# Reordering two chunk-state operations and two small VectorE operations in a gated delta rule kernel

## What was changed

Four places are touched. `decay_b` is cut into its two halves, and VectorE's `state_scale` and `state(0)` come between them. `rhs(1)` comes before `decay_qk`. `rhs(0)` and `q_norm` move to the later part of the step, on either side of `rhs(3)`. On TensorE, `from_state_k(1)` comes before the projection of Z instead of behind it.

```diff
--- before.py
+++ after.py
@@ -1044,14 +1044,17 @@
             def gram_of(bank_):
                 return bank_[:, :].rearrange("p (c g n) -> p c g n", c=2, g=2)
 
-            def decay_b(p):
-                if real(p):
-                    wait(dve, gram, p + 1)
-                    wait(dve, e_ready, p + 1)
-                    wait(dve, b_lo_ready, p)
-                    nc.vector.tensor_tensor(b32[:, 0:2, :], gram_of(g0)[:, :, 0, :], of(e, p)[:, 0:2, :], ALU.mult)
-                    nc.vector.tensor_tensor(b32[:, 2:4, :], gram_of(g1)[:, :, 0, :], of(e, p)[:, 2:4, :],
-                                            ALU.mult).then_inc(b_raw, 1)
+            def decay_b(i, p):
+
+                if real(p):
+                    if i == 0:
+                        wait(dve, gram, p + 1)
+                        wait(dve, e_ready, p + 1)
+                        wait(dve, b_lo_ready, p)
+                    two = slice(2 * i, 2 * i + 2)
+                    last = nc.vector.tensor_tensor(b32[:, two, :], gram_of((g0, g1)[i])[:, :, 0, :], of(e, p)[:, two, :], ALU.mult)
+                    if i == 1:
+                        last.then_inc(b_raw, 1)
 
             def decay_qk(p):
                 if real(p):
@@ -1211,13 +1214,12 @@
                 convolve(V, 3, a - 1)
                 mask_level(3, a - 2)
                 inverse_norm(a - 1)
-                decay_b(a - 1)
+                decay_b(0, a - 1)
                 state_scale(a - 1)
                 state(0, a - 3)
-                rhs(0, a - 2)
-                q_norm(a - 1)
+                decay_b(1, a - 1)
+                rhs(1, a - 3)
                 decay_qk(a - 1)
-                rhs(1, a - 3)
                 mask_level(4, a - 2)
                 gated(a - 4)
                 out_sums(a - 4)
@@ -1240,7 +1242,9 @@
                 fill(1, a)
                 convolve(K, 3, a)
                 residual(a - 2)
+                rhs(0, a - 2)
                 rhs(3, a - 3)
+                q_norm(a - 1)
                 fill_low(a)
                 fill(2, a)
                 fill(3, a)
@@ -1590,9 +1594,9 @@
                 state_update(0, a - 3)
                 tx_level(3, a - 2)
                 turn_v(a - 1)
+                from_state_k(1, a - 3)
                 project(Z, a - 1)
                 fill(0, a)
-                from_state_k(1, a - 3)
                 z_level(4, a - 2)
                 turn_o(a - 4)
                 solve(1, a - 3)
```

## What the kernel has to compute

```python
qkv = conv(x @ Wqkv)                 # causal, 4 taps, then silu
q, k = l2norm(q) * DK ** -0.5, l2norm(k)
def step(M, inp):                    # M: 128 x 128 state of one head
    q_t, k_t, v_t, b_t, g_t = inp
    M = M * exp(g_t)
    Mk = k_t @ M
    M = M + outer(k_t, (v_t - Mk) * b_t)
    return M, q_t @ M
out = out * rsqrt(mean(out * out) + EPS) * norm_w * silu(z)
y = out.reshape(b, l, VAL_DIM) @ Wout
```

## Baseline

| | |
|---|---|
| median of 3 runs | 2712.16 us (2711.93 to 2714.58) |
| profiled execution, its own time | 2713.0 us |
| its span in the profile | 2711.2 us |
| TensorE busy | 2630.7 us (97%) |
| VectorE busy | 2242.5 us (83%) |
| ScalarE busy | 2246.5 us (83%) |
| GpSimd busy | 2018.6 us (74%) |
| granted TensorE clock, mean | 0.991 |

### One profiled run, no edit

How to read it: one execution, slowest core, us unless ns; L and a number is a source line. 1 busy time by engine, 2 the same in 40 slices (tenths; PEclk the granted TensorE clock), 3 DMA queues, 4 the chain that set the end, 5 groups by cost and what they waited for, 6 DMA issues and landing times.

```text
span 2711.2 us, 71108 instructions
## 1 busy us (share of the span) xinstructions
PE 2630.7 (97%) x23972; PEld 2304.5 (85%) x23972; DVE 2242.5 (83%) x4904; ACT 2246.5 (83%) x7476; POOL 2018.6 (74%) x1823
## 2 busy tenths in 40 slices
PE   5799999999999999999999999999999999998998
PEld 4688888888888888888888888888888888886886
DVE  6788888888888888888888888888888888886453
ACT  4688888888888888888888888888888888887675
POOL 3487787777877777778778777787777877776664
PEclk8999999999999999999999999999999999998999
DMA  6222222222222222223222222222222222320010
GB/s 214 91 96 93 83 103 73 103 95 81 95 85 91 97 80 96 102 72 105 82 93 95 73 102 93 83 96 85 89 104 71 104 85 83 128 75 32 18 46 32
DMA packets 77957, 238.82 MB, mean 88 GB/s; under 512 B 8480, under 2 KB 23712, under 8 KB 61472
## 3 DMA queue, kind: packets, MB, share of 16 engines
q1 hardware_dynamic: 77600, 234.26, 24.4%
HBM read 221.12 MB, written 13.11 MB: 86 GB/s over the span
## 4 chain that ended last, share of the span: by engine, by line
PE 90%; DVE 3%; ACT 3%; issue 2%; POOL 1%; DMA 0%; SPq 0%; DVEq 0%; ACTq 0%; POOLq 0%
PE pj L1337 26%; PE pj L1492 9%; PE tr L1344 9%; PE g L1384 8%; PE st L1446 5%; PE op L1466 4%; PE op L1467 4%; PE st L1476 4%; PE st L1453 3%; PE g L1519 3%; PE bk L1405 2%; PE bk L1416 2%; PE bk L1419 2%; PE pj L1519 1%; PE bk L1436 1%
## 5 line engine op out<-in xcount | busy, mean ns | idle before, releaser
L1002 DVE SCALAR_TENSOR_TENSOR conv<-pj,cw,conv 128x511 f32<-128x511 f32 (+2 forms) x1152 | 846.9, 744 | 50.0 <-ACT conv L688 35.9
L1337 PE MATMUL pj<-xt,w_hi 128*128 128x512 f32 x2048 | 684.6, 416 | 0.0
L494 POOL TENSOR_TENSOR kq<-kq,cum 128x512 f32<-128x512 f32 x256 | 441.8, 1745 | 0.0
L1337 PE MATMUL pj<-xt,w_lo 128*128 128x512 f32 x1024 | 404.5, 395 | 0.0
L523 POOL TENSOR_TENSOR inv<-inv,x 128x512 f32<-128x512 f32 x128 | 148.6, 1161 | 334.3 <-ACT inv L747 334.3
L1337 PEld LDWEIGHTS pj<-xt,w_hi 128*128 128x128 f32 x2048 | 348.6, 190 | 46.1
L688 ACT ACTIVATE conv<-pj,cw 128x512 f32<-128x512 f32 x384 | 266.1, 693 | 119.1 <-PE pj L1337 109.1
L1079 DVE TENSOR_TENSOR y<-bk,mask 128x256 f16<-128x256 f32 x512 | 216.3, 422 | 170.0 <-PE bk L1405 163.7
L530 POOL TENSOR_TENSOR attn<-attn,part 128x512 f32<-128x512 f32 x256 | 327.4, 1279 | 0.0
L707 ACT ACTIVATE squares_out<-tr 128x128 bf16<-128x128 f32 x1024 | 273.6, 299 | 45.9 <-PE tr L1344 45.9
L1492 PE MATMUL pj<-wo,yt 128*128 128x256 f32 x1024 | 284.9, 401 | 1.5 <-DVE yt L1132 1.1
(11 more groups left out here) (265 smaller groups left out, 7884.3 us busy)
## 6 DMA issues: line engine op xcount, KB each, us to landing
xt<-xt_scratch SPq DMA_DIRECT2D x126, 1024.0 KB, 4.8
decay<-decay_scratch SPq DMA_DIRECT2D x128, 256.0 KB, 5.3
cum<-cumdecay_scratch SPq DMA_DIRECT2D x128, 256.0 KB, 5.5
w_raw<-in_w_heads SPq DMA_DIRECT2D x16, 512.0 KB, 6.9
xt_scratch<-xt SPq DMA_DIRECT2D x8, 512.0 KB, 3.8
x_in<-in_x SPq DMA_DIRECT2D x8, 512.0 KB, 4.1
out<-kq SPq DMA_DIRECT2D x16, 256.0 KB, 2.3
kq<-in_x SPq DMA_DIRECT2D x6, 512.0 KB, 5.5
```

Source lines behind the costliest of these rows:

```text
L494: last = nc.gpsimd.tensor_tensor(part, part, of(cum, p)[:, :], ALU.mult)
L1002: nc.vector.scalar_tensor_tensor(out=conv[:, i, j:SEQ], in0=pj[:, i % 2, 0:SEQ - j], scalar=cw[:, i, p // NSEQ, TAPS - 1 - j:TAPS - j], in ...
L1337: last = nc.tensor.matmul(pj[:, i % 2, :], w[:, kt, cols], x_[:, kt, :], start=(n == 0), stop=(n == 3 * KT - 1))
```

## Forecast, written ahead of the run

The prediction took TensorE, busy 97% of the span, as the bound. Up to 0.25 us a step (32 us) won, most lost again through b, left 0.08 us times 128, 10 us: 2702 us, range 2680 to 2718.

## On the chip

The edit hardly moved the run time (-0.2%).

The changed kernel takes 2706.64 us (median of 20 runs, 2703.31 to 2712.82) against 2712.52 us for the kernel before (20 runs, 2708.15 to 2714.75). The ratio is 0.998 with a 95% interval of [0.9974, 0.9987], so it is faster by about 0.2%, 5.9 us by the medians. The profiled execution has a span of 2703.0 us against 2711.2 us.

The account below looks back on a forecast made before the run.

Parts of the forecast that it names:

- The wait in front of the solve: TensorE, transposes of `turn_o` to solve of chunk 1: 0.25 us lost waiting for `rhs(1)`, up to 32 us in all.
- Late because VectorE works in order behind q_norm: VectorE: `rhs(1)` is late behind `q_norm`, which takes 1.00 us as it and GpSimd's scaling of b block each other.
- The loss put on b: GpSimd to ScalarE: b and b_hi about 0.25 us later, so `z_first` starts near 1503.57 instead of the possible 1503.40.
- The slower case: State's copy waits for TensorE's state update: b 0.45 us later, `z_first` slips 0.1 us a step, 2725 us; slower 0.18.
- The net size: Whole step: of up to 0.25 us won, about 0.08 us remains, times 128: 10 us.

## Looking back

### Why the prediction was right in sign and near in size, and where its reasons failed

The main cause: the right-hand side of chunk 1 (`rhs(1)`) waited for two things that arrived together, its turn in VectorE's queue and a product of keys and state on TensorE (`from_state_k(1)`), and the change brought both forward. From the transposes of the output to the product behind the solve of chunk 1 TensorE took 886 ns before and 694 ns after, 0.19 us less. Of this, 0.10 us came back as a wait of the output projection for VectorE's gating and 0.03 us in small shifts, and a mean step became 0.057 us shorter, 18.664 instead of 18.721 us. Times 128 this is 7.3 us; measured were 5.9 us.

- **The wait in front of the solve, estimated at 0.25 us a step: right in place, 0.19 us in size.** The prediction gave the four transposes 0.35 of the 0.56 us from their start to the solve; without the wait this distance is 0.47 us. So the wait itself was 0.09 us, and the other 0.10 us were the solve's weight load, which could not start before the wait ended and held up the product behind the solve (0.325 us before, 0.223 us after). The Trainium skill says, in "TensorE: Matmul & The Clock Gate" (section "Architectural detail: the array is 16× 32×32, not 1× 128×128"), that TensorE's queue can pull weight loads ahead of matmuls in flight. The trace agrees: without the wait the load starts 0.11 us ahead of its matmul, with it the two start together.
- **"Late because VectorE works in order behind q_norm": only half of the cause.** The stall of that small operation is real: it took 1.00 us in the step read, ended within 0.02 us of GpSimd's scaling of b (the decayed gram of the keys), and takes 0.155 us on average at its new place. Over 115 steps of the kernel before it was held like this in 72; in 42 of the others `rhs(0)`, just ahead of it, was held instead, for 1.21 us. The Trainium skill states in "SBUF — State Buffer" (section "Who interferes with whom") that a VectorE instruction with two SBUF inputs contends with a GpSimd instruction that reads SBUF, and that the ports they share are an exclusive lock. The trace agrees: both held operations have two inputs in SBUF, and operations of VectorE with an input in PSUM ran beside the same scaling at their usual 0.35 to 0.42 us. But with these two operations moved away and nothing else changed, the kernel took 2710.77 us against 2711.58 us, a ratio of 1.0001 [0.9993, 1.001]: VectorE then stood 1.12 us waiting for the product of keys and state, which TensorE reached only after the projection of Z. With that product early and VectorE's order put back except for the split of `decay_b`, it took 2716.17 us, a ratio of 1.0013 [1.0004, 1.0022]. Neither part is worth anything by itself, since each path hid behind the other. The prediction does not name the second path; that its gain came at all is luck, since the change moved that product too.
- **The loss put on b, complete 0.25 us later and holding TensorE's first level of the inversion (`z_first`): wrong.** This is the step that failed. GpSimd did start 0.16 us later in the step (508 to 670 ns after `turn_v`, the transposes that begin it), but without the collision its scaling became shorter by 0.11 us, from 1.15 to 1.04 us on average, and the half-precision copy b_hi was ready only 0.05 us later and still 0.20 us ahead of `z_first`, which reads it. Nor had `z_first` waited for it before: b_hi was ready 0.42 us ahead on average. The prediction moved the chain on with the old duration, though it had itself said that the collision would go.
- **What took the gain back instead: the gating.** It can start only when the transposes of the output are done, and takes 0.75 us. From those transposes to the output projection TensorE had 1.57 us before; the transposes and the gating need about 1.48 us, so only 0.09 us of the 0.19 us could be kept. With 0.22 us of other work put in front of the output projection, the kernel took 2688.24 us, 18 us less than the changed one, which shows this wait to be the one that bound. That is more than the 13 us of the wait (0.10 us in 128 steps), because the projection's weight load can then go ahead, which it could not in the kernel before either: from the projection to the next product it is 0.955 us before, 0.967 us in the changed kernel and 0.866 us there. Whether that order would gain in the kernel before was not run.
- **The slower case, the state's copy waiting for TensorE's update: it did not come about.** In the changed kernel VectorE shows no idle time in front of the copy. The copy has to come early all the same. With the two halves of the grams' scaling put together again, ahead of the copy, TensorE waited for the copy in front of the projection of Z and the kernel took 2742.4 us. So the split is no price that the change pays; it is what makes the early product possible.
- **The net size was near by chance of errors that cancel.** Predicted were 0.08 us a step left of 0.25; measured were 0.06 us left of 0.19, with the loss in another place.

### What to carry to other kernels

Before you price the removal of a wait, ask for every input of the waiting instruction when it arrives: the releaser that a profile names is only one of them, and a second that ends at the same time makes half of a change worth nothing. Then follow the engine that got free to its next wait, and count the chain that feeds it from the same start; here the spare time of 0.09 us could be worked out from the old trace: 1.57 us from the transposes to the projection, of which the transposes, the gating and the hand-overs between them need 1.48. When a change removes a collision, use the shorter duration in every chain that the operation is part of.

### What the runs showed of the hardware

A wait of TensorE that ends at a weight load cost more than the wait: filling a wait of 0.10 us in front of the output projection shortened the step by 0.15 us, and removing one of 0.09 us in front of the solve shortened the next distance by another 0.10 us.

A VectorE operation of four columns, 0.155 us by itself, took up to 1.00 us beside GpSimd's scaling. GpSimd can pay as well. In the step of the kernel before that was read, `rhs(0)`, also with its inputs in SBUF, began 0.02 us before GpSimd's scaling and took its usual 0.34 us; the scaling took 1.22 us, and `q_norm` was held. In another step `rhs(0)` began as close to it, was held itself for 1.21 us, and the scaling took 1.04 us:
```profile
1500.59 0.34 DVE L1109 SCALAR_TENSOR_TENSOR r<-v_tok,kn,zeros 128x128 f32<-128x128 f32 x1
...
1538.12 1.21 DVE L1109 SCALAR_TENSOR_TENSOR r<-v_tok,kn,zeros 128x128 f32<-128x128 f32 x1
```
```profile
1538.14 1.04 POOL L461 TENSOR_TENSOR b<-b,f 128x512 f32<-128x512 f32 x1 [0.90 <-DVE f L1041]
```
The first form was seen in 72 of 115 steps, the second in 42; what decides between them the traces do not show. In both the solve started 0.56 us behind the transposes.

The part of the kernel behind the last `turn_v` took between 246.0 and 255.9 us in the six profiled executions: 65.5 to 74.2 us for the last steps, in which the pipeline runs empty, and 178.6 to 181.8 us for what follows, which no experiment changed. The granted clock of the stretch from 2470 to 2550 us was on the mean 0.94 of full speed in the kernel before, 0.98 in the changed one and 0.89 in the kernel with the halves together, whose part was the longest. A difference of 5 us between two profiled spans of this kernel is therefore no evidence on a step; the distances inside the steps are.
